# Narrow diagonal scores share a bank, key loads in smaller pieces, and the last norm inside the last pipeline

## The edit

The units of a block's diagonal chunk are grouped: of the 128-column tiles four heads share one bank and one maximum, of the 256-column tiles two; the 384- and 512-column ones stay single. The keys of chunk 0 are loaded four heads at a time, each load with its own semaphore, the keys of chunks 2 and 3 after blocks 4 and 6, and the placing of block 0's maxima comes ahead of the last loads of the start. `lay_out` models the start, the time that placing takes and the units that can fill it, and lets the units of the next block in one step earlier. The last norm, its transposes and stores move from their own block into the last slots of the six layers' pipeline, into banks of `pj` and `tb`.

```diff
--- before.py
+++ after.py
...
             ones_placed = sem1("ones_placed")
-            k_loaded = [sem1(f"k_loaded{c}") for c in range(NCH)]
+            k_loaded = {c: sem1(f"k_loaded{c}") for c in range(1, NCH)}
+            first_keys = [sem1(f"first_keys{q}") for q in range(QUADS)]
             q_loaded = [sem1(f"q_loaded{s}") for s in range(QSLOTS)]
...
-                return [(hh, ii, kc) for kc in range(chunk_of(b) + 1) for hh in range(QUAD) for ii in range(4)]
...
+                c = chunk_of(b)
+                units = [(range(hh, hh + 1), ii, kc) for kc in range(c) for hh in range(QUAD) for ii in range(4)]
+                for ii, n in enumerate((4, 2, 1, 1)):
+                    units += [(range(hh, hh + n), ii, c) for hh in range(0, QUAD, n)]
+                return units
...
             SC = 3
-            FIRST, FIRST_TURN = 26, 20
+            FIRST, FIRST_TURN = 22, 13
...
+            PLACING = 28 * BANK
...
                 users += [("unit", k) for k in range(FIRST_TURN, FIRST)]
-                now, reader, freed, k, turn, made, ends = 0, 0, [0] * len(users), FIRST, 1, {0: 0}, {}
+                now, reader, freed, k, turn, made, ends = 0, 0, [], FIRST, 1, {}, {}
+                for n, (kind, which) in enumerate(users):
+                    if n >= SC:
+                        now = max(now, freed[-SC] + 200)
+                    if kind == "turn":
+                        now += 300
+                        freed.append(now + 2000)
+                        placed = {0: now + PLACING}
+                        continue
+                    of, u = ALL_UNITS[which]
+                    hh, ii, kc = units_of(of)[u]
+                    w = len(hh) * width(ii, kc, chunk_of(of))
+                    now += w + len(hh) * P
+                    reader = max(reader, now + 480) + 5 * w // 2 + 144
+                    freed.append(reader)
+                    if u == len(units_of(of)) - 1:
+                        reader += 500
+                        made[of] = reader
                 for b in range(BLOCKS):
...
                             first = k
+                            begins = placed[b] if j == 0 and place == 0 else now
                             while k < len(ALL_UNITS):
                                 of, u = ALL_UNITS[k]
-                                due = of <= b or (of == b + 1 and j >= (1 if chunk_of(b) == 0 else 2))
+                                due = of <= b or (of == b + 1 and j >= 1)
                                 held = (of >= b + QSLOTS or of - 2 not in made
...
                                 free = freed[-SC] + 200
-                                if not due and (held or free > now + 100):
+                                waiting = turn in made and turn <= b + 1 and max(now, begins) > made[turn] + 700
+                                if waiting or (not due and (held or free > max(now + 100, begins - 700))):
                                     break
                                 hh, ii, kc = units_of(of)[u]
-                                w = width(ii, kc, chunk_of(of))
-                                now = max(now, free) + w + (P if kc == chunk_of(of) else 0)
+                                w = len(hh) * width(ii, kc, chunk_of(of))
+                                now = max(now, free) + w + (len(hh) * P if kc == chunk_of(of) else 0)
                                 reader = max(reader, now + 480) + 5 * w // 2 + 144
...
                             if turn in made and turn <= b + 1 and turn < BLOCKS:
-                                if late or (now > made[turn] + 700 and now > freed[-SC] + 200):
+                                if late or max(now, begins) > made[turn] + 700:
                                     now = max(now, freed[-SC] + 200, made[turn] + 500) + 300
                                     freed.append(now + 2000)
+                                    placed[turn] = now + PLACING
                                     users.append(("turn", turn))
...
                                     turn += 1
+                            now = max(now, begins)
                             now += cols + diag if place < 4 else 4 * cols + 480
...
+                    def load_first_keys(quad):
+                        sp.wait_ge(parts_stored[1], 16)
+                        heads = slice(QUAD * quad, QUAD * (quad + 1))
+                        for b in range(PARTS):
+                            sp.dma_start(k_rows[b * PARTS * DK:(b + 1) * PARTS * DK, 0, heads, :],
+                                         k_parts[0, heads, :, :, :].rearrange("h d a t -> (d a) h t")
+                                         ).then_inc(first_keys[quad], 16)
...
                     load_queries(0)
-                    load_keys(0)
+                    load_first_keys(0)
                     store_queries(1)
...
                     load_queries(1)
+                    load_first_keys(1)
                     store_queries(2)
...
                     load_queries(2)
-                    load_queries(3)
+                    load_first_keys(2)
                     store_queries(3)
                     store_keys(3)
+                    place_max(0)
+                    load_queries(3)
+                    load_first_keys(3)
                     load_keys(1)
-                    place_max(0)
-                    place_max(1)
-                    load_keys(2)
-                    load_keys(3)
                     for b in range(BLOCKS):
-                        if 1 <= b and b + 1 < BLOCKS:
+                        if b + 1 < BLOCKS:
                             place_max(b + 1)
...
                             load_queries(b + QSLOTS)
+                        if b in (4, 6):
+                            load_keys(b // 2)
...
                         v.wait_ge(sc_full, k + 1)
-                        v.tensor_reduce(mpart[b % 2][:, 4 * hh + ii, kc:kc + 1],
-                                        sc_bank[unit_slot[k] % SC][:, 0:width(ii, kc, chunk_of(b))], AX.X,
-                                        ALU.max).then_inc(sc_free, 1)
+                        n = width(ii, kc, chunk_of(b))
+                        v.tensor_reduce(mpart[b % 2][:, 4 * hh[0] + ii:4 * hh[-1] + ii + 1:4, kc],
+                                        sc_bank[unit_slot[k] % SC][:, 0:len(hh) * n].rearrange("p (h n) -> p h n", n=n),
+                                        AX.X, ALU.max).then_inc(sc_free, 1)
...
                         hh, ii, kc = units_of(b)[u]
-                        c, h = chunk_of(b), heads_of(b)[hh]
+                        c = chunk_of(b)
                         n = width(ii, kc, c)
...
                             pe.wait_ge(q_loaded[b % QSLOTS], 16 * PARTS * (b // QSLOTS + 1))
-                        if b % QUADS == 0 and kc == c:
+                        if u == 0 and c == 0:
+                            pe.wait_ge(first_keys[b], 16 * PARTS)
+                        if b % QUADS == 0 and kc == c and c >= 1:
                             pe.wait_ge(k_loaded[c], 16 * PARTS)
...
                         last = kc == c
-                        mm = pe.matmul(bank[:, 0:n], q[0:QROWS, hh, ii * P:(ii + 1) * P],
-                                       k_rows[0:QROWS, kc, h, 0:n], start=True, stop=not last, skip_group_check=True)
-                        if last:
-                            mm = pe.matmul(bank[:, n - P:n], ident_bf[:], mask_qk[:], start=False,
-                                           stop=True, skip_group_check=True)
+                        for e, one in enumerate(hh):
+                            mm = pe.matmul(bank[:, e * n:(e + 1) * n], q[0:QROWS, one, ii * P:(ii + 1) * P],
+                                           k_rows[0:QROWS, kc, heads_of(b)[one], 0:n], start=True, stop=not last,
+                                           skip_group_check=True)
+                            if last:
+                                mm = pe.matmul(bank[:, (e + 1) * n - P:(e + 1) * n], ident_bf[:], mask_qk[:], start=False,
+                                               stop=True, skip_group_check=True)
                         mm.then_inc(sc_full, 1)
...
             f_bank = [sb_[:, r * BANK:(r + 1) * BANK] for r in range(2)]
+            out_bank = [bank[:, r * BANK:(r + 1) * BANK] for bank in (pj, tb) for r in range(2)]
...
             f_out = sem2("f_out")
+            l_full, normed3, out_made, stored = (sem2(x) for x in ("l_full", "normed3", "out_made", "stored"))
+            stats3, power3, apply3, _, _ = group_norm("ln3", sb)
...
+            LAST_TILE = NT * DEPTH - 1 + COUNT0
+            LAST_CHUNKS = (DEPTH - 1) * NCH + COUNT0
...
+            def outputs_at(l, c, k):
...
+                if isinstance(l, int) and l == DEPTH:
+                    return {(0, 2): (0, 1), (0, 3): (2,), (1, 3): (3,)}.get((c, k), ())
+                return ()
...
                     run_slots(sp, chunk)
+                    for n in range(NT // 4):
```

(37 more changed lines are left out.)

## The computation

```python
x = x + layernorm(attn(layernorm(x), w_attn, w_proj))
x = x + layernorm(ffn(layernorm(x), Wqkv, q_scale, k_scale, Wo, ln_g, ln_b, W1, b1, W2, b2))

def attn(x, w_attn, w_proj):                 # T = 2048, 16 heads, DK = 8
    q, k, v = heads(x @ w_attn.T)
    a = softmax(mask_causal(q @ k.T * DK ** -0.5))
    return (a @ v) @ w_proj.T

def ffn(x, ...):                             # DEPTH = 6, 16 heads of 64, windows of 32
    for i in range(6):
        x = window_attention(shift_tokens(x)) + x      # l2-normed q and k, rotary, window and the one before
        x = W2(a * gelu(gate)) + b2 + x                # a, gate from the normed, shifted x
    return x
```

## Where the time went without the edit

| what | value |
|---|---|
| time, median of 3 runs | 2288.2 us (2286.68 to 2292.41) |
| time of the profiled execution | 2297.92 us |
| span in the profile | 2294.1 us |
| TensorE (PE) busy | 2142.2 us, 93% |
| VectorE (DVE) busy | 1943.0 us, 85% |
| ScalarE (ACT) busy | 1773.8 us, 77% |
| GpSimd (POOL) busy | 1152.2 us, 50% |

### One profiled run, no edit

How to read it: one execution, slowest core, us unless ns; L and a number is a source line. 1 busy time by engine, 2 the same in 40 slices (tenths; PEclk the granted TensorE clock), 3 DMA queues, 4 the chain that set the end, 5 groups by cost and what they waited for, 6 DMA issues and landing times. The chain is left out here.

```text
span 2294.1 us, 54326 instructions
## 1 busy us (share of the span) xinstructions
PE 2142.2 (93%) x21396; PEld 1312.6 (57%) x21396; DVE 1943.0 (85%) x2696; ACT 1773.8 (77%) x2166; POOL 1152.2 (50%) x507
## 2 busy tenths in 40 slices
PE   5899999996699999999999999999999999999994
PEld 2333333323276666666666666666666666766662
DVE  6588899904599999989998999989999899999983
ACT  2345556694488899899898899889999899899872
POOL 1000000002476676766766766756766666767640
PEclk7689999998799999999999999999999999999998
DMA  5200000003011111111211111111111111211110
GB/s 144 54 16 12 12 6 12 1 1 90 10 44 33 29 57 47 48 29 29 65 39 39 38 38 47 47 39 29 56 41 36 41 36 47 57 35 36 35 29 28
DMA packets 54860, 88.07 MB, mean 38 GB/s; under 512 B 16265, under 2 KB 37575, under 8 KB 54599
## 3 DMA queue, kind: packets, MB, share of 16 engines
q1 hardware_dynamic: 54599, 84.46, 13.3%
HBM read 29.51 MB, written 4.19 MB: 15 GB/s over the span
## 5 line engine op out<-in xcount | busy, mean ns | idle before, releaser
L969 POOL TENSOR_TENSOR prod_s<-qk_n,tab 128x1024 f32<-128x1024 f32 x192 | 450.6, 2369 | 506.1 <-DVE qk_n L1104 506.1
L1371 PE MATMUL pj<-wqkv_sb,xs 128*128 128x512 f32 x1152 | 574.4, 622 | 15.8 <-ACT xs L1227 10.4
L1053 POOL TENSOR_TENSOR rnorm<-ssum,minus_half 128x32 f32<-128x32 f32 x96 | 521.4, 5431 | 20.3 <-DVE ssum L1098 20.1
L524 ACT ACTIVATE probs<-st 128x1024 f32<-128x1024 f32 (+3 forms) x320 | 272.3, 895 | 207.6 <-PE st L612 105.9
L453 DVE TENSOR_REDUCE mpart<-sc 128x1 f32<-128x512 f32 (+3 forms) x640 | 347.6, 604 | 79.0 <-PE sc L589 49.4
L1371 PEld LDWEIGHTS pj<-wqkv_sb,xs 128*128 128x128 f32 x1152 | 198.6, 192 | 181.8 <-issue 156.0
L1118 DVE TENSOR_TENSOR prod_c<-prod_c,prod_s 128x1024 f32<-128x1024 f32 x192 | 234.9, 1224 | 5.6 <-POOL prod_s L969 2.3
L1111 DVE TENSOR_TENSOR prod_c<-qk_n,tab 128x1024 f32<-128x1024 f32 x192 | 234.6, 1222 | 3.3
L1092 DVE TENSOR_REDUCE ssum<-squares 128x16 f32<-128x1024 f32 x192 | 224.7, 1212 | 10.4 <-ACT squares L1238 10.4
L1380 PEld LDWEIGHTS tb<-ident,prod_c 128*128 128x128 f32 x1536 | 177.0, 141 | 88.5 <-issue 78.7
L410 POOL CAST nm<-negm 16x128 bf16<-16x128 f32 x16 | 4.5, 281 | 433.5 <-ACT negm L503 433.5
(11 more groups left out here) (134 smaller groups left out, 3800.0 us busy)
## 6 DMA issues: line engine op xcount, KB each, us to landing
v_odd<-v_even SPq DMA_DIRECT2D x96, 384.0 KB, 3.5
v_odd<-v_even SPq DMA_DIRECT2D x96, 128.0 KB, 3.4
wqkv_sb<-in_L_ffn_Wqkv_dram SPq DMA_DIRECT2D x18, 512.0 KB, 3.7
q_rows<-q_parts SPq DMA_DIRECT2D x48, 96.0 KB
k_rows<-k_parts SPq DMA_DIRECT2D x12, 384.0 KB
wo_sb<-in_L_ffn_Wo_dram SPq DMA_DIRECT2D x6, 512.0 KB, 4.0
rot<-const_rot_dram SPq DMA_DIRECT2D x1, 2048.0 KB, 10.7
w_sb<-in_L_ffn_W_dram SPq DMA_DIRECT2D x6, 341.0 KB
```

The lines of the kernel that those rows point to most:

```text
L524: a.activation(probs[n % 2][:, 2 * r:2 * r + 2, off:BANK], st_bank[r][:, :, off:BANK], ACT.Exp, scale=float(DK) ** -0.5).then_inc(exp_done ...
L969: eng.tensor_tensor(dst[:, :, ::-1, :], src, table.broadcast_to([P, HEADS, 2, DIM_HEAD // 2]), ALU.mult).then_inc(sin_done[p], 1)
L1053: g.tensor_tensor(rnorm[:].rearrange("p k h -> p (k h)"), ssum[:].rearrange("p k h -> p (k h)"), minus_half[:, 0:2 * HEADS], ALU.pow).then ...
L1371: last = pe.matmul(pj[:, r * BANK:(r + 1) * BANK], xs[s][:], wqkv_sb[:, cols], start=True, stop=True)
```

## On the chip

Change in run time: -2.8%.

The changed kernel takes 2224.89 us (median of four runs, 2224.17 to 2225.71) against 2288.61 us (now with a fourth run, 2286.68 to 2292.41): ratio 0.972, 95% interval 0.9703 to 0.9737, 63.7 us faster. The forecast was 2269 us, range 2255 to 2284. The span in the profile falls from 2294.1 to 2223.2 us. The profiled execution before took 2297.92 us, 9.3 us over its median, so the two traces differ by 70.9 us, a little more than the medians.

What follows compares the result with a forecast made beforehand. It took TensorE to bound the first attention once fed, so gains come from its idle or slow start (10 + 3 + 3 = 16 us) and the end (net 3 us): 2288.2 - 16 - 3 = 2269 us, range 2255 to 2284 us.

Steps and rivals of the forecast that it cites:

- TensorE sets the pace, and the maxima are off the path: First attention: TensorE, busy 49.09 of 50 us from 150 us on, sets the pace; fewer, wider maxima on VectorE gain nothing.
- Of the 15.7 us of waits for placed maxima 10 come back, and 3 of the first keys: First attention's start: 10 of 15.7 us waits for maxima's rows in q_rows come back, plus 3 us waiting for first keys.
- 3 us from the clock: First attention's start, 30 to 150 us: the clock falls less after shorter pauses, worth 3 us.
- The last norm in the pipeline: 9 us saved, 6 us lost: Kernel's end: three output groups normalised earlier save some 9 us, delay before the 2251.16 us write costs 6, net 3.
- The rival: Start and end: waits only move, clock low to 150 us, early groups gain nothing, 2290 us; within 0.3% 0.12, slower 0.04.

## Looking back

### Why the direction was right and the size under a third

**The main cause** of the 63.7 us is the new placing of the score matmuls in TensorE's order in the first attention. By the last copy of an attention result, the kernel before is at 535.7 us and the changed one at 488.1 us, 47.6 us apart. The new order of transfers alone brings it to 524.8 us (10.9 us), and the new layout on top of that, with single maxima, to 486.3 us (38.5 us). The other way round, the new layout with the old order of transfers stands at 506.0 us (29.7 us), and the new order on top of it brings 17.9 us. So the layout is worth 30 to 39 us and the order 11 to 18 us, and each is worth more when the other is there. These are figures of one profiled execution each; that of the kernel before was 9.3 us over its median, so by the medians the shares are some us less.

**What the layout does.** It turns and places a block's row of maxima at the start of the block before in most blocks, instead of after its third step, and makes the units that this needs earlier. With the turning put back to the third step, and the units laid out anew around it, the last copy came 13.4 us later in the profile and the median was 17.4 us higher, 2242.25 us. In that kernel 3 to 7 units stand ahead of the first matmul of blocks 1 to 4, and it is still 23.4 us sooner at the last copy than the kernel before with the new order, which has 1 to 3 there. Its profiled execution was 7.5 us under its median, so this may be some us too much. The changed kernel has none to 2 units in those places: there the early turning alone has the maxima placed in time. What the fuller start (22 units, many in shared banks, two whole blocks in place of 26 single ones) is worth by itself wasn't tried.

**"TensorE sets the pace, and the maxima are off the path" held.** The shared banks took 18.1 us of 128-column maxima down to 10.9 us on VectorE, and the first attention did not get shorter by it: with single maxima its last copy came at 486.3 us, with shared ones at 486.3 to 488.1 us in three traces. With single maxima the kernel was 11.3 us slower all the same, but behind the first attention, see the layers below.

**"Of the 15.7 us of waits for placed maxima 10 come back, and 3 of the first keys" priced only the order of the transfers.** From 30 to 150 us TensorE idled 28.0 us before, 15.2 us with the new order alone, and 3.8 us after the whole change. So the order by itself brought 12.9 us of idle time, about the 13 us of the forecast, but by another split: the waits for placed maxima gave back 4.6 us and not 10 (11.1 us were left, in five pieces of at most 2.5 us), while the waits of 5.4 and 3.8 us for queries and keys at the start were gone. The forecast passed over the layout, which took away another 11 us of idle time.

**"3 us from the clock" is the term that failed most.** Over those 120 us the granted clock was 0.55, 0.71 and 0.71, and after the change 0.72, 0.98 and 0.91. TensorE's busy time times the missing share of the clock is 29.2 us before and 13.2 us after: 16 us, which with 24.2 us less idle time makes the 40 us more work that is done by 150 us. The forecast tied the clock to shorter pauses, and shorter pauses did not bring it back: with the new order alone no wait for placed maxima was longer than 2.5 us, and the same product was 31.5 us. In that trace the clock is 1.00 from 90 to 95 us, then TensorE waits 2.32 us for placed maxima, and from 100 to 110 us it runs at 0.50, the lower of its two levels, though it is busy 9.8 of the 10 us. With six matmuls whose result nothing reads put ahead of each wait for placed maxima in the first six blocks of that kernel (and the wait for the bank that they write put ahead of them), the granted clock went from 0.70 to 1.00 (60 to 100 us) and from 0.72 to 0.80 (100 to 150 us), and the last copy came 14.1 us sooner; the medians are 8.2 us apart, so the 14.1 us may be some us too high. The Trainium skill, "TensorE: Matmul & The Clock Gate", section "HAM oscillation — how this bites in real kernels", says that waits between bursts put the clock back to half and that the cost is paid in each burst. By that rule the clock belongs into the sum as a term of its own, and the run with the filled waits agrees, with 14.1 us.

**"The last norm in the pipeline: 9 us saved, 6 us lost" was half right.** 9.9 us were saved (18.9 to 9.0 us from the last write of Y). The loss was not there: the third chunk's write of Y starts 8.14 us after VectorE's last product of gate and value for it, before 7.87 us, and the last write comes 23.87 us behind that, before 24.04 us. VectorE's 7.12 us of idle time took in the two groups whole. With the old last norm the changed kernel took 2234.47 us, 9.6 us more, and had the 18.9 us again.

**The six layers were not in the forecast at all.** First to last write of Y went from 1517.6 to 1503.1 us, though the loop is the same. Before, one interval in four was 70.3 to 74.6 us in place of 67.5 us, after each load of the feed-forward weights. With 15 instructions more on TensorE ahead of the loop, and nothing else, the changed kernel got four intervals of 70.2 to 70.7 us, 1513.2 us in all, and took 2233.00 us. TensorE's program ahead of the loop is 28 instructions shorter in the changed kernel than in the one before. The four traces of kernels whose loop stands where the changed kernel's does have 1502.9 to 1506.7 us from the first to the last write of Y; the three whose loop stands 15 instructions later have 1512.5 to 1513.2 us. So 8 to 10 of the 63.7 us most likely hang on where the loop stands: that is shown by adding instructions to the changed kernel, and inferred for the kernel before. Its trace has a further 4 us there, in an execution 9.3 us above its median.

**The rival** (the waits only move and the clock stays low, 2290 us) failed, since the units filled time in which TensorE stood: 24.2 us less idle time by 150 us, at a higher clock in all three stretches.

### What to carry to other kernels

Where an engine's clock falls after a pause, price a short wait by the slow stretch behind it as well: look at the granted clock of the stretch, not only at the idle time. Start a result that has to go through a slow path (turn, split, place by DMA) as early as its inputs allow, and keep matmuls in hand for the time that it takes. When a change shortens or lengthens a program ahead of an untouched loop, compare the loop's intervals before you put its time down to the change.

### What the runs showed of the hardware that was not expected

**A loop's speed depended on the place of its instructions.** With 15 instructions more on TensorE ahead of an untouched loop, four of its intervals were 70.2 to 70.7 us instead of 67.5 us. In the trace before, TensorE stopped twice at one group of 64-column matmuls, a few microseconds after the issue of the feed-forward loads; TensorE's weight loads there:

```profile
1515.48 0.19 PEld L1371 LDWEIGHTS pj<-wqkv_sb,xs 128*128 128x128 f32 x1 [0.24 <-issue]
1518.48 0.23 PEld L1425 LDWEIGHTS ub<-ptbd,v_odd 128*64 128x64 f32 x4 [2.82 <-issue]
...
1519.64 0.20 PEld L1425 LDWEIGHTS ub<-ptbd,v_odd 128*64 128x64 f32 x3
1521.69 0.18 PEld L1425 LDWEIGHTS ub<-ptbd,v_odd 128*64 128x64 f32 x1 [1.85 <-issue]
```

The view of the DMA queues of the kernel before, 1500 to 1510 us and then 1515 to 1520 us:

```profile
q8 instruction: 1, 0.02, 0.6%
q14 instruction: 1, 0.01, 0.4%
...
q8 instruction: 2, 0.03, 3.8%
q14 instruction: 1, 0.01, 0.5%
```

0.6% of 16 engines over 10 us is 0.96 us for one packet of instructions; 3.8% over 5 us is 3.0 us for two, 1.5 us each, while 145 of 327 packets were under 512 B. "Issue" names no partner, so that TensorE waited there for instructions behind the many small packets is a reading that fits and is not shown. Shown is that the stops hang on the 15 instructions: from 700 to 1900 us the longest pause of this kind at that group is 0.8 us in the changed kernel and 2.2 us with the 15 instructions. The Trainium skill, "Runtime: NRT & Kernel Launch", section "Instruction fetch mechanics", says that each engine's instructions arrive in blocks by a DMA queue of its own while the block before is executed. This trace agrees in that its packets of instructions are on queues of their own, q8 and q14.

**A pause of 2.3 us was followed by 10 us at half clock.** In the kernel before with the new transfer order alone, the granted clock is 0.50 from 100 to 110 us behind a wait of 2.32 us, with TensorE busy 9.8 of the 10 us.

**Useless work made the kernel faster.** 36 matmuls of 512 columns that nothing reads brought 14.1 us at the last copy of the first attention in that kernel, and 8.2 us between the medians (2280.13 and 2271.94 us, on different chips).
